# The skip term u * D of a Mamba layer: from a diagonal matmul on TensorE to one more VectorE instruction per tile

## The chip, the cores and the metric

The kernel runs on one core of one Trainium2 chip. The metric is the device time of one execution in microseconds (us). The engines are TensorE (PE in the profile; its weight loads are PEld), VectorE (DVE), ScalarE (ACT), GpSimd (POOL) and SyncE (SP), which issues most DMAs.

## The reference, cut to what matters

Four layers run one after the other: an attention block, a mixture of experts with SwiGLU, a Mamba block, and a linear mixture of experts. The change is in the Mamba block, over 8 batches of 512 tokens with 512 inner channels and 16 states:

```
u  = silu(conv(xi))                       # per channel d
dA = exp(dt * A);  dBu = dt * u * B       # per channel and state
h_t = dA_t * h_{t-1} + dBu_t
y_t = sum over the 16 states of h_t * C_t
y  = y + u * Dp                           # the skip term; Dp is one number per channel
y  = y * silu(z)
out = y @ W_out
```

## The kernel before, in words

The Mamba phase (`mamba_phase`) works on a tile `v` of 128 channels by 512 tokens; there are 4 tiles in each of 8 batches, so 32 tiles. Each tile has 8 units `q`, and a unit is two of the 16 states. So the phase is a row of 256 units, and the program of each engine walks the same list of slots, one unit in each:

- ACT makes `dA` of unit s+1 in PSUM (`da_ps`, two buffers) with two exponentials (L1818, L1819), after a copy of one column (L1817).
- POOL makes `dbu` of unit s+2 (L1769).
- DVE runs the recurrence of unit s as one scan over 128x1024 elements. For 5 of 8 units it scans in place in PSUM (L1902) and multiplies by C itself (L1908, giving `hc`). For the 3 units named in `POOL_PAIRS` it scans into SBUF (L1900), and POOL multiplies by C (L1775, giving `hp`).
- PE adds the two states of the unit into the tile's sum `y_ps` (two PSUM buffers) with matmuls by the identity (L1953). An fp32 matmul stands in the trace as two MATMUL records. Ahead of the first unit of a tile PE first multiplies `u` by a diagonal matrix `diag_d` that holds Dp (L1950); this opens the sum.

Between the units a schedule written out by hand (`SCHEDULE`, 32 slots to a batch) puts the other work: the projections `xi` and `z`, the convolution, `xd`, `dt`, the transposes `tr` and the output matmuls `out` of this or the next batch. PE does a task in its slot, ACT two slots later, DVE three slots later, POOL four. Each engine does all of it in program order, and a task cannot overtake.

The task `final` (L1911 to L1914, four to a batch) closes a tile: DVE waits for the tile's sum and for `silu(z)`, and multiplies the two into `u`. Its semaphore `yg_ready` frees the buffer of `y_ps` for the next tile but one, and after the fourth tile it lets PE start `out`. The task `dt` on DVE is a chain of three instructions, each waiting for the one before: L1932 (a scalar_tensor_tensor that reads and writes PSUM), L1934, L1936. The task `silu_u` on ACT (L1850) reads 128x2048 elements between two loads of a function table.

The diagonal matrices are made earlier, in the second layer (`moe_swiglu_phase`), by DVE: `diag` for the convolution (L1137) and `diag_d` (L1141, four instructions). They and the weights lie in memory behind a stretch of `ABOVE` words that the earlier layers use.

Of the kernel before, what the change touches and what calls it, by code (L numbers as in the profile page):

```python
# [7 lines left out]
ALU = mybir.AluOpType  # L8
# [5 lines left out]
P = 128  # L14
# [1058 lines left out]

class LayerWeights:

    ABOVE = 42240
    BIAS_AT, SCALE_AT, HI_AT, LO_AT, DIAG_AT = 22, 31, 34, 36, 41

    def __init__(self, nc, sem):
        with ExitStack() as ctx:  # L1080
            sb = lambda name, shape, dt=F32: ctx.enter_context(nc.sbuf_tensor("lw_" + name, shape, dt))
            sb("below", [P, self.ABOVE])
            self.ident = sb("ident", [P, P])
            self.cols = sb("cols", [P, 4, 9])
            self.lnc = sb("lnc", [P, 2, 2])
            self.a_neg = sb("a_neg", [P, ND, DS])
            self.xd_one = sb("xd_one", [XR, 1])
            self.diag = sb("diag", [P, ND, 4, P])
            self.diag_d = sb("diag_d", [P, ND, P])
            self.wi_hi, self.wi_lo = (sb(f"wi_{s}", [P, 2, 2 * DI], F32R) for s in ("hi", "lo"))  # L1090
            self.wo = sb("wo", [P, ND, D])
            self.wx = sb("wx", [P, ND, XR])
            self.wdt = sb("wdt", [DTR + 1, DI])
            self.raw = sb("raw", [P, 2, 2 * DI])
        self.loaded, self.bias_made, self.cols_set, self.scaled, self.hi_done = (sem("lw_" + q) for q in ("loaded", "bias_made", "cols_set", "scaled", "hi_done"))
# [39 lines left out]
    def diagonal(self, dve, d, k):  # L1135

        dve.tensor_scalar(self.diag[:, d, k, :], self.ident[:, :], self.cols[:, d, k:k + 1], None, ALU.mult)  # L1137

    def diagonal_d(self, dve, d):

        dve.tensor_scalar(self.diag_d[:, d, :], self.ident[:, :], self.cols[:, d, 6:7], None, ALU.mult)  # L1141


def moe_swiglu_phase(nc, sem, A, x_io, route, experts, layer):
# [4 lines left out]
    with ExitStack() as ctx:  # L1149
# [34 lines left out]
        with nc.Block() as block:  # L1184
# [52 lines left out]
            @block.vector  # L1237
            def _(dve):
                for t in SLOTS:
                    if (k := expert(t, Experts.LOWER)) is not None:  # L1240
                        experts.lower_parts(dve, k)
                    if (q := tile(t + 1)) is not None:
                        dve.wait_ge(S["hi_ready"], q + 1)
                        if t == layer.BIAS_AT + 8:
                            layer.take_bias(dve, t_ps[:, 0, 2 * P:])
                        dve.tensor_tensor(xsT_lo[:, q % 2, :, :], t_ps[:, 0, 0:2 * P].rearrange("p (k t) -> p k t", k=2), xsT_hi[:, q % 2, :, :],
                                          ALU.subtract).then_inc(S["lo_ready"], 1)
                    if (q := tile(t)) is not None:
                        dve.wait_ge(S["silu_ready"], q + 1)
                        dve.tensor_tensor(g[:, q % 2, :], g[:, q % 2, :], y_ps[:, q % 2, 1, 0:F], ALU.mult).then_inc(S["g_ready"], 1)  # L1250
                    if (q := tile(t - 1)) is not None:
                        dve.wait_ge(S["gT_hi_ready"], q + 1)
                        dve.tensor_tensor(gT_lo[:, q % 2, 0:2, :], gT_in(0, 2), gT_hi[:, q % 2, 0:2, :], ALU.subtract)
                        dve.tensor_tensor(gT_lo[0:96, q % 2, 2, :], gT_in(2, 3), gT_hi[0:96, q % 2, 2, :], ALU.subtract).then_inc(S["gT_lo_ready"], 1)
                    if (q := tile(t - 2)) is not None:
                        dve.wait_ge(S["o_ready"], q + 1)
                        dve.wait_ge(xs_loaded[q % XS], 16 * (q // XS + 1))
                        if q > 2:
                            sum_landed(dve, q - 3)
                        dve.tensor_scalar(o[:, q % 3, :], o_ps[:, q % 2, 0:D], xs[:, q % XS, D + 1:D + 2], None, ALU.mult).then_inc(S["o_scaled"], 1)  # L1260
                    if 0 <= t - layer.SCALE_AT < 2:
                        layer.scale(dve, t - layer.SCALE_AT)
                    if 0 <= t - layer.LO_AT < 4:
                        layer.lower(dve, t - layer.LO_AT)
                    if 0 <= t - layer.DIAG_AT < 8:
                        d, k = divmod(2 * (t - layer.DIAG_AT), 4)
                        layer.diagonal(dve, d, k)
                        layer.diagonal(dve, d, k + 1)
                    if 0 <= t - layer.DIAG_AT - 8 < ND:
                        layer.diagonal_d(dve, t - layer.DIAG_AT - 8)  # L1270

            @block.tensor
            def _(pe):
# [369 lines left out]
def mamba_phase(nc, sem, A, layer, x_in, x_out):  # L1643

    with ExitStack() as ctx:
        sb = lambda name, shape, dt=F32: ctx.enter_context(nc.sbuf_tensor("mb_" + name, shape, dt))
        ident, cols, a_neg, xd_one, diag, diag_d = layer.ident, layer.cols, layer.a_neg, layer.xd_one, layer.diag, layer.diag_d
        wi_hi, wi_lo, wo, wx, wdt = layer.wi_hi, layer.wi_lo, layer.wo, layer.wx, layer.wdt
        fix = sb("fix", [P, 4])
        zero1 = sb("zero1", [P, 1])  # L1650
# [20 lines left out]

        names = """prep a_exp x_stored const_set x_loaded stats_done var_ready a_made ln_done rs_ready
                   newton norm_ready h_ready f_ready hT_hi_ready z_ready u_ready scr_written ex_steps ex_ready dt_steps dtu_ready
                   da_ready dbu_ready scan_done hc_ready hp_ready y_summed yg_ready"""
        S = {q: sem("mb_" + q) for q in names.split()}
        f_used = [sem(f"mb_f_used{r}") for r in range(2)]
        bb_loaded, cb_loaded = ([sem(f"mb_{q}_loaded{r}") for r in range(NP)] for q in ("bb", "cb"))
# [46 lines left out]
        with nc.Block() as block:  # L1724
# [159 lines left out]
            def _(dve):  # L1884
# [5 lines left out]
                for s in SLOTS:  # L1890
# [18 lines left out]
                    for kind, i, m in tasks(s - 3):  # L1909
                        if kind == "final":  # L1910
                            v = ND * m + i  # L1911
                            dve.wait_ge(S["y_summed"], tile_summed[v])
                            dve.wait_ge(S["z_ready"], m + 1)
                            dve.tensor_tensor(u[:, m % 2, i, :], y_ps[:, v % 2, :], z[:, v % 5, :], ALU.mult).then_inc(S["yg_ready"], 1)  # L1914
                        if kind == "ln":
                            dve.wait_ge(S["x_loaded"], 16 * (m + 1))
                            wait(dve, S["h_ready"], m)
                            for k in range(4):
                                dve.bn_stats(stats[:, k, :], xin[:, k, :]).then_inc(S["stats_done"], 1)
                            dve.wait_ge(S["stats_done"], 4 * m + 4)  # L1920
                            for k in range(4):
                                last = dve.bn_aggr(mv[:, k, :], stats[:, k, :])
                            last.then_inc(S["var_ready"], 1)
                        if kind == "tr":
                            f, used = filled(dve, "tr", i, m)
                            dve.wait_ge(S["hT_hi_ready"], 2 * m + i + 1)
                            dve.tensor_tensor(hT_lo[:, i, :], f, hT_hi[:, i, :], ALU.subtract).then_inc(used, 1)
                        if kind == "dt":
                            v = ND * m + i
                            dve.wait_ge(S["ex_ready"], v + 1)  # L1930
                            f, used = filled(dve, "dt", i, m)
                            dve.scalar_tensor_tensor(f, f, -1.0, ex[:, :], ALU.add, ALU.subtract).then_inc(S["dt_steps"], 1)  # L1932
                            dve.wait_ge(S["dt_steps"], 2 * v + 1)
                            dve.tensor_tensor(f, lg[:, :], f, ALU.subtract).then_inc(S["dt_steps"], 1)  # L1934
                            dve.wait_ge(S["dt_steps"], 2 * v + 2)
                            dve.tensor_tensor(dt[:, i % 2, :], f, dt[:, i % 2, :], ALU.add).then_inc(used, 1)  # L1936
                        if kind == "out":
                            f, used = filled(dve, "out", i, m)
                            r_2 = res[:, m % 3, 2 * i:2 * i + 2, :]
                            dve.tensor_tensor(r_2, f.rearrange("p (a c) -> p a c", a=2), r_2, ALU.add).then_inc(used, 1)  # L1940

            @block.tensor
            def _(pe):
                for s in SLOTS:
                    for q in sums_at(s):
                        v = q // NP
                        src = hp[:, turn(q) % 3, :, :] if by_pool(q) else hc[:, turn(q) % 2, :, :]
                        if q == tile_first[v]:
                            wait(pe, S["yg_ready"], v - 1)
                            pe.matmul(y_ps[:, v % 2, :], diag_d[:, v % ND, :], u[:, v // ND % 2, v % ND, :], start=True, stop=False)  # L1950
                        multiplied(pe, q)
                        for j in range(2):
                            last = pe.matmul(y_ps[:, v % 2, :], ident[:, :], src[:, j, :], start=False, stop=(q == tile_last[v] and j == 1))  # L1953
                        last.then_inc(S["y_summed"], 1)
                    for kind, i, m in tasks(s):
                        whole = kind.removesuffix("_a")
# [126 lines left out]
```

## Time and profile before

| | |
|---|---|
| median of 3 runs | 2299.26 us (2295.93 to 2300.35) |
| the profiled execution: its time, its span | 2300.35 us, 2298.6 us |
| the Mamba phase's units in the trace | from 1081.7 us to 1985 us |
| mean granted TensorE clock | 0.909 |

The span is from the first to the last instruction, so 1.75 us of the execution lie outside it. A clock of 1.00 is 2.4 GHz and 0.50 is 1.2 GHz; a value in between is a mean over a stretch. "Idle before" in a row is the time that the engine did nothing ahead of the instruction, with what ended the wait.

### The profile page before, as it was taken

What the parts mean: (1) busy time and instruction counts of PE and PEld (TensorE: products, weight loads), DVE (VectorE), ACT (ScalarE), POOL (GpSimd) and SP (SyncE); (2) the same over time, 40 slices, a digit from 0 to 9 for tenths busy, and PEclk for the clock granted to TensorE, in tenths of its full rate; (3) what the DMA queues carried; (4) which work ended last, traced back from release to release, by engine and by line L of the source; (5) the groups of instructions that cost most, each with busy time, mean ns of one, the idle gap of its engine ahead of it and who ended that gap; (6) DMA issues with size and microseconds to landing.
All of it is one profiled execution on the core that took longest, in us unless ns stands there. A gap on an engine that the chain in (4) does not pass through costs nothing. (4 is left out here: it accounts for less than half of the span.)

```text
span 2298.6 us, 32626 instructions
## 1 busy us (share of the span) xinstructions
PE 1941.0 (84%) x9846; PEld 1136.6 (49%) x9846; DVE 1694.2 (74%) x2406; ACT 1198.6 (52%) x2466; POOL 1430.1 (62%) x1164
## 2 busy tenths in 40 slices
PE   2499999999873999947989898989898987569998
PEld 1234444444433999933444444444444433257776
DVE  4488777787744656522999999999999999655654
ACT  1066666666652433325676767676767574223222
POOL 7334435543342444422999999999999999444444
PEclk9699989898876999978999999999999999879999
DMA  3554444453143544424040404040404040101110
GB/s 81 103 110 101 103 96 108 111 124 100 51 153 127 100 70 75 76 39 157 0 148 19 148 19 148 19 148 19 148 19 148 10 148 9 60 7 37 36 36 19
DMA packets 231216, 185.57 MB, mean 81 GB/s; under 512 B 148729, under 2 KB 201601, under 8 KB 231058
## 3 DMA queue, kind: packets, MB, share of 16 engines
q1 hardware_dynamic: 216178, 162.61, 25.1%
q0 software_dynamic: 13296, 17.77, 4.4%
q10 hardware_dynamic: 1584, 3.24, 0.4%
q8 instruction: 80, 1.31, 0.2%
q14 instruction: 78, 0.64, 0.1%
HBM read 134.07 MB, written 49.49 MB: 80 GB/s over the span
## 5 line engine op out<-in xcount | busy, mean ns | idle before, releaser
L1769 POOL TENSOR_TENSOR mb_dbu<-mb_dtu,mb_bbc 128x1024 f32<-128x1024 f32 x256 | 600.4, 2361 | 41.8 <-DVE mb_hp L1900 29.6
L473 ACT ACTIVATE ex_plain<-at_t_ps 128x512 f32<-128x512 f32 x512 | 289.4, 595 | 185.9 <-PE at_t_ps L851 180.7
L1902 DVE TENSOR_TENSOR_SCAN mb_da_ps<-mb_da_ps,mb_dbu 128x1024 f32<-128x1024 f32 x160 | 365.3, 2283 | 12.6 <-ACT mb_da_ps L1819 12.6
L1953 PE MATMUL mb_y_ps<-mb_hc,lw_ident 128*128 128x512 f32 x640 | 323.9, 631 | 57.2 <-DVE mb_hc L1908 57.2
L610 DVE TENSOR_REDUCE at_mx<-at_s_ps 128x2 f32<-128x1024 f32 x256 | 310.8, 1219 | 51.4 <-PE at_s_ps L860 49.1
L860 PE MATMUL at_s_ps<-ex_w 48*128 48x512 f32 x512 | 228.1, 507 | 38.4 <-DVE at_mx L610 24.9
L851 PE MATMUL at_t_ps<-ex_w 64*128 64x512 f32 x512 | 221.7, 490 | 12.6 <-ACT ex_plain L473 6.7
L1953 PEld LDWEIGHTS mb_y_ps<-mb_hc,lw_ident 128*128 128x128 f32 x640 | 123.7, 199 | 215.7 <-issue 127.0
L1775 POOL TENSOR_TENSOR mb_hp<-mb_hp,mb_cbc 128x1024 f32<-128x1024 f32 x96 | 226.6, 2361 | 0.0
L1211 POOL DMA_INDIRECT x<-m_o,m_xs x71 | 113.7, 1602 | 172.8 <-DMA x<-m_o,m_xs 111.5
L1900 DVE TENSOR_TENSOR_SCAN mb_hp<-mb_da_ps,mb_dbu 128x1024 f32<-128x1024 f32 x96 | 218.8, 2279 | 2.5 <-ACT mb_da_ps L1819 2.5
L1908 DVE TENSOR_TENSOR mb_hc<-mb_da_ps,mb_cbc 128x1024 f32<-128x1024 f32 x160 | 196.0, 1225 | 18.3 <-DVE mb_da_ps L1902 0.5
L1817 ACT ACTIVATE mb_da_ps<-mb_zero 128x1 f32<-128x1 f32 x256 | 43.3, 169 | 289.0 <-DVE mb_hc L1908 240.2
L1953 PE MATMUL mb_y_ps<-mb_hp,lw_ident 128*128 128x512 f32 x384 | 190.9, 621 | 0.0
L851 PEld LDWEIGHTS at_t_ps<-ex_w 64*128 64x128 f32 x512 | 87.6, 195 | 172.7 <-ACT ex_plain L473 127.9
L1818 ACT ACTIVATE mb_da_ps<-mb_dt,lw_a_neg 128x512 f32<-128x512 f32 x256 | 172.5, 674 | 0.1
L1819 ACT ACTIVATE mb_da_ps<-mb_dt,lw_a_neg 128x511 f32<-128x511 f32 x256 | 171.8, 671 | 0.0
L1300 PE MATMUL m_y_ps<-ex_w,m_xsT_hi 128*128 x568 | 156.8, 337 | 0.0
L1415 POOL TENSOR_TENSOR m_odd<-m_odd,m_odd_in 128x256 f32<-128x256 f32 x96 | 70.8, 738 | 133.3 <-ACT m_odd_in L1473 130.0
L871 PE MATMUL at_o_ps<-ex_plain 128*32 128x512 f32 x1024 | 146.7, 646 | 0.1
L422 POOL CAST at_qk_hi<-at_qk 128x512 fp32r<-128x512 f32 x32 | 19.6, 611 | 185.8 <-DVE at_qk L754 185.8
L860 PEld LDWEIGHTS at_s_ps<-ex_w 48*128 48x128 f32 x512 | 89.6, 198 | 58.7 <-DVE at_mx L610 37.3
(317 smaller groups left out, 4107.7 us busy)
## 6 DMA issues: line engine op xcount, KB each, us to landing
mb_bbc<-mb_scr SPq DMA_DIRECT2D x64, 512.0 KB, 5.4
mb_cbc<-mb_scr SPq DMA_DIRECT2D x64, 512.0 KB, 4.7
ex_w<-at_scr SPq DMA_DIRECT2D x384, 64.0 KB, 2.3
m_xs<-rt_rows SPq DMA_DIRECT2D x71, 129.0 KB
at_scr<-at_qk_hi SPq DMA_DIRECT2D x32, 256.0 KB
at_scr<-at_qk_lo SPq DMA_DIRECT2D x32, 256.0 KB
at_xin<-in_x SPq DMA_DIRECT2D x32, 128.0 KB, 2.3
ex_plain<-in_x SPq DMA_DIRECT2D x8, 512.0 KB
```

What stands on the lines that cost most here:

```text
L473: act.activation(probs[:, c, h, :], t_ps[:, k % 2, :], ACT.Exp, scale=SCALE).then_inc(exp_done, 1)
L610: dve.tensor_reduce(out, s_ps[:, m % 2, :, :], AX.X, ALU.max).then_inc(max_done, 1)
L851: pe.matmul(t_ps[:, k % 2, :], of_head(kst, r, h, 64, c), of_head(qst, r, h, 64), start=True, stop=True).then_inc(t_ready, 1)
L860: last = pe.matmul(s_ps[:, m % 2, a, :], of_head(qst, u % 4, h + 2 * a, 48, c), of_head(kst, u % 4, h + 2 * a, 48), start=True, stop=True)
L1769: pool.tensor_tensor(dbu[:, q % 3, :, :], dtu_2, bbc[:, 2 * p:2 * p + 2, :], ALU.mult).then_inc(S["dbu_ready"], 1)
L1775: pool.tensor_tensor(hp[:, r, :, :], hp[:, r, :, :], cbc[:, 2 * p:2 * p + 2, :], ALU.mult).then_inc(S["hp_ready"], 1)
L1818: act.activation(da_ps[:, q % 2, 0, :], dt[:, d % 2, :], ACT.Exp, scale=a_neg[:, d, 2 * p:2 * p + 1])
L1819: act.activation(da_ps[:, q % 2, 1, 1:T], dt[:, d % 2, 1:T], ACT.Exp, scale=a_neg[:, d, 2 * p + 1:2 * p + 2]).then_inc(S["da_ready"], 1)
L1900: dve.tensor_tensor_scan(hp[:, t % 3, :, :].rearrange("p j t -> p (j t)"), da, add, 0.0, ALU.mult, ALU.add).then_inc(S["scan_done"], 1)
L1902: dve.tensor_tensor_scan(da, da, add, 0.0, ALU.mult, ALU.add).then_inc(S["scan_done"], 1)
L1908: dve.tensor_tensor(hc[:, t % 2, :, :], da_ps[:, r, :, :], cbc[:, 2 * p:2 * p + 2, :], ALU.mult).then_inc(S["hc_ready"], 1)
L1953: last = pe.matmul(y_ps[:, v % 2, :], ident[:, :], src[:, j, :], start=False, stop=(q == tile_last[v] and j == 1))
```

## The change

The diagonal matmul is removed from PE, and the first identity matmul of a tile opens the sum in its place (`start=True`). The task `final` on DVE gets a scalar_tensor_tensor ahead of its multiply: `y_ps = u * Dp + y_ps`, in place in PSUM, with Dp read as a column `cols[:, i, 6:7]`. The multiply then waits for it on a new semaphore, `y_used`. `diag_d` and the four instructions that fill it go away, and `ABOVE` grows by 256 words, so that what lies behind it moves by 1 KB.

```diff
-    ABOVE = 42240
+    ABOVE = 42496
...
-            self.diag_d = sb("diag_d", [P, ND, P])
...
-    def diagonal_d(self, dve, d):
-
-        dve.tensor_scalar(self.diag_d[:, d, :], self.ident[:, :], self.cols[:, d, 6:7], None, ALU.mult)
...
-                    if 0 <= t - layer.DIAG_AT - 8 < ND:
-                        layer.diagonal_d(dve, t - layer.DIAG_AT - 8)
...
                             dve.wait_ge(S["y_summed"], tile_summed[v])
                             dve.wait_ge(S["z_ready"], m + 1)
+                            dve.scalar_tensor_tensor(y_ps[:, v % 2, :], u[:, m % 2, i, :], cols[:, i, 6:7], y_ps[:, v % 2, :], ALU.mult, ALU.add).then_inc(S["y_used"], 1)
+                            dve.wait_ge(S["y_used"], v + 1)
                             dve.tensor_tensor(u[:, m % 2, i, :], y_ps[:, v % 2, :], z[:, v % 5, :], ALU.mult).then_inc(S["yg_ready"], 1)
...
                         if q == tile_first[v]:
                             wait(pe, S["yg_ready"], v - 1)
-                            pe.matmul(y_ps[:, v % 2, :], diag_d[:, v % ND, :], u[:, v // ND % 2, v % ND, :], start=True, stop=False)
                         multiplied(pe, q)
                         for j in range(2):
-                            last = pe.matmul(y_ps[:, v % 2, :], ident[:, :], src[:, j, :], start=False, stop=(q == tile_last[v] and j == 1))
+                            last = pe.matmul(y_ps[:, v % 2, :], ident[:, :], src[:, j, :], start=(q == tile_first[v] and j == 0), stop=(q == tile_last[v] and j == 1))
```

## Rows read from the trace of the kernel before

**Rows 1.** The page: busy time of each engine, and DVE over 40 slices of the span.

```profile
PE 1941.0 (84%) x9846; PEld 1136.6 (49%) x9846; DVE 1694.2 (74%) x2406; ACT 1198.6 (52%) x2466; POOL 1430.1 (62%) x1164
...
DVE  4488777787744656522999999999999999655654
```

**Rows 2.** Busy time by stretches of the Mamba phase: one of eight, and their sum.

```profile
1212.00:1324.00 112.00, 102.08 (x263) 49.61 (x263) 107.52 (x79) 76.24 (x146) 106.66 (x55) 0.95 0.25 86
...
sum 884.00, PE 789.64 PEld 375.88 DVE 847.64 ACT 581.78 POOL 843.22; mean PE 98.70 PEld 46.99 DVE 105.96 ACT 72.72 POOL 105.40
```

**Rows 3.** Groups by line, 1080 to 2090 us: busy, mean ns of one, idle before.

```profile
L1769 POOL TENSOR_TENSOR mb_dbu<-mb_dtu,mb_bbc 128x1024 f32<-128x1024 f32 x254 | 595.7, 2361 | 41.7 <-DVE mb_hp L1900 29.6 <-DVE mb_da_ps L1902 10.7
...
L1950 PE MATMUL mb_y_ps<-mb_u,lw_diag_d 128*128 128x512 f32 x64 | 34.4, 618 | 0.0
...
L1914 DVE TENSOR_TENSOR mb_u<-mb_y_ps,mb_z 128x512 f32<-128x512 f32 x32 | 21.4, 669 | 6.4 <-PE mb_y_ps L1953 6.4
```

**Rows 4.** Waits of DVE, 1100 to 1985 us: total, times, longest.

```profile
DVE mb_da_ps L1902 <- ACT mb_da_ps L1819: 12.1, 8, 1.7
DVE mb_u L1914 <- PE mb_y_ps L1953: 2.6, 4, 1.4
...
DVE mb_hc L1908 <- PE mb_y_ps L1953: 0.4, 1, 0.4
```

**Rows 5.** DVE in order of time: a `final` and a `dt` (start, duration).

```profile
1229.86 0.66 DVE L1914 TENSOR_TENSOR mb_u<-mb_y_ps,mb_z 128x512 f32<-128x512 f32 x1
1230.44 2.29 DVE L1902 TENSOR_TENSOR_SCAN mb_da_ps<-mb_da_ps,mb_dbu 128x1024 f32<-128x1024 f32 x1
...
1236.17 0.67 DVE L1932 SCALAR_TENSOR_TENSOR mb_f_ps<-mb_f_ps,mb_ex 128x512 f32<-128x512 f32 x1
1236.88 0.70 DVE L1934 TENSOR_TENSOR mb_f_ps<-mb_lg,mb_f_ps 128x512 f32<-128x512 f32 x1
1237.61 0.69 DVE L1936 TENSOR_TENSOR mb_dt<-mb_f_ps,mb_dt 128x512 f32<-128x512 f32 x1
1238.22 2.29 DVE L1902 TENSOR_TENSOR_SCAN mb_da_ps<-mb_da_ps,mb_dbu 128x1024 f32<-128x1024 f32 x1
```

**Rows 6.** Groups of DVE by line and form, whole span, with a column scalar.

```profile
L1542 DVE SCALAR_TENSOR_TENSOR m_x<-m_o_ps,m_comb,m_x 128x256 f32<-128x256 f32 x128 | 61.7, 482 | 37.5 <-PE m_o_ps L1613 33.9
...
L754 DVE TENSOR_SCALAR at_qk<-at_f_ps,at_bqk 128x512 f32<-128x512 f32 x32 | 23.9, 748 | 26.8 <-PE at_f_ps L886 26.7
...
L1932 DVE SCALAR_TENSOR_TENSOR mb_f_ps<-mb_f_ps,mb_ex 128x512 f32<-128x512 f32 x32 | 21.8, 682 | 33.2 <-ACT mb_lg L1881 33.2
...
L1141 DVE TENSOR_SCALAR lw_diag_d<-lw_ident,lw_cols 128x128 f32<-128x128 f32 x4 | 1.1, 275 | 0.0
```

**Rows 7.** DVE in order of time: the second layer, and the fourth.

```profile
925.27 0.52 DVE L1250 TENSOR_TENSOR m_g<-m_g,m_y_ps 128x352 f32<-128x352 f32 x1 [1.58 <-ACT m_g L1228]
...
926.63 0.27 DVE L1141 TENSOR_SCALAR lw_diag_d<-lw_ident,lw_cols 128x128 f32<-128x128 f32 x1
...
2020.86 2.29 DVE L1056 TENSOR_TENSOR m_work<-m_work,m_order 128x32 f32<-128x32 f32 x1
...
2030.08 0.19 DVE L1056 TENSOR_TENSOR m_work<-m_work,m_order 128x32 f32<-128x32 f32 x1
```

**Rows 8.** PE in order of time, 1255 to 1271 us.

```profile
1257.53 1.13 PE L1950 MATMUL mb_y_ps<-mb_u,lw_diag_d 128*128 128x512 f32 x2
...
1270.46 1.50 PE L1953 MATMUL mb_y_ps<-mb_hc,lw_ident 128*128 128x512 f32 x2 [3.22 <-DVE mb_hc L1908]
```

**Rows 9.** Seven us from where PE starts again: busy times, then PE's clock, DMA.

```profile
1270.40:1277.40 7.00, 6.94 (x15) 3.46 (x16) 5.62 (x4) 6.90 (x9) 7.00 (x5) 0.76 0.00 1
1384.40:1391.40 7.00, 6.93 (x12) 3.87 (x13) 5.62 (x4) 6.90 (x9) 7.00 (x5) 0.56 0.00 0
...
1613.70:1620.70 7.00, 6.94 (x19) 3.23 (x20) 5.62 (x4) 6.90 (x9) 7.00 (x5) 1.00 0.00 1
```

**Rows 10.** DVE in order of time: `final` instructions that waited for PE.

```profile
1287.56 0.69 DVE L1914 TENSOR_TENSOR mb_u<-mb_y_ps,mb_z 128x512 f32<-128x512 f32 x1 [0.41 <-PE mb_y_ps L1953]
...
1402.81 0.69 DVE L1914 TENSOR_TENSOR mb_u<-mb_y_ps,mb_z 128x512 f32<-128x512 f32 x1 [1.41 <-PE mb_y_ps L1953]
...
1988.79 0.69 DVE L1914 TENSOR_TENSOR mb_u<-mb_y_ps,mb_z 128x512 f32<-128x512 f32 x1 [3.79 <-PE mb_y_ps L1953]
```

More of the change, by code:

```diff
@@ L1646, in mamba_phase @@
         sb = lambda name, shape, dt=F32: ctx.enter_context(nc.sbuf_tensor("mb_" + name, shape, dt))
-        ident, cols, a_neg, xd_one, diag, diag_d = layer.ident, layer.cols, layer.a_neg, layer.xd_one, layer.diag, layer.diag_d
+        ident, cols, a_neg, xd_one, diag = layer.ident, layer.cols, layer.a_neg, layer.xd_one, layer.diag
         wi_hi, wi_lo, wo, wx, wdt = layer.wi_hi, layer.wi_lo, layer.wo, layer.wx, layer.wdt
@@ L1673, in mamba_phase @@
                    newton norm_ready h_ready f_ready hT_hi_ready z_ready u_ready scr_written ex_steps ex_ready dt_steps dtu_ready
-                   da_ready dbu_ready scan_done hc_ready hp_ready y_summed yg_ready"""
+                   da_ready dbu_ready scan_done hc_ready hp_ready y_summed y_used yg_ready"""
         S = {q: sem("mb_" + q) for q in names.split()}
```

## Prediction, made before the changed kernel was run

> **What bounds the kernel now.** Read the page first. Over the whole span PE is the busiest engine and DVE stands well behind it [rows 1]. That share is an average over four layers, and it misleads here. The DVE line by slices shows a run of nines in the stretch that the change touches. So the next view is busy time by stretches of the Mamba phase [rows 2]. In each full stretch of 112 us DVE is busy for 106 to 108 us, POOL for 105 to 107, PE for about 102. Three engines look nearly full, and busy time alone does not tell which one the others wait for.
>
> The waits of DVE do [rows 4]. In 885 us DVE waits 12.1 us for ACT, in eight waits of at most 1.7 us, and 2.6 + 0.4 = 3.0 us for PE. Beyond that it runs one instruction into the next; the rest of its unbusy time is its own hand-over between two dependent instructions. POOL, by contrast, sat idle 41.7 us, and what ended that idle time was DVE's scans [rows 3]. PE too waits for DVE (3.22 us in [rows 8], ended by `hc`). So in this phase DVE sets the pace, the others hang on it, and 1 us more of DVE work costs 1 us unless it falls into one of those few waits.
>
> **What is removed.** The 64 records of L1950 are 32 fp32 matmuls, busy 34.4 us together, 1.07 us each [rows 3]. They leave an engine that is not the limit. They can give back at most what DVE waits for PE: 3.0 us [rows 4]. The four instructions that fill `diag_d`, 275 ns each, 1.1 us [rows 6], ran in the second layer on a DVE that waits about 1.6 us for ACT in each step there [rows 7]; they were hidden by that wait and their removal gives nothing (1.1 us at most). Moving the weights by 1 KB issues nothing; I price it at nothing, and no row bounds it more closely.
>
> **What is added.** DVE gets 32 scalar_tensor_tensor instructions of 128x512, and each is followed by a wait for itself. Nothing in the trace is exactly that, but two rows are close. L1932 has the same operation, size and memories (PSUM and SBUF in, PSUM out) and a constant as its scalar: 682 ns [rows 6]. L754 has the size and a scalar read from a column, from PSUM: 748 ns. L1542 is the same operation with a column scalar on half the elements, 482 ns. A column instead of a constant thus seems to cost some 65 ns, and I take 0.75 us for the instruction.
>
> The wait comes on top. In the `dt` chain the next instruction starts 0.71 us after L1932 started, though L1932 lasted 0.67 us: 0.04 us more [rows 5]. The multiply of `final` behind it then no longer starts under the tail of the scan. Before, the next scan follows 0.58 us after its start; L1936, which stands behind such a wait, holds 0.61 us. That is 0.03 us more. Per tile: 0.75 + 0.04 + 0.03 = 0.82 us, and 32 x 0.82 = 26.2 us. From below, by L1932's own step: 0.71 + 0.03 = 0.74, so 23.7 us. From above, as two instructions of the size of L1542: 0.96 + 0.07 = 1.03, so 33.0 us. I take 26.2, since L754 has the full size.
>
> The Trainium skill, in "VectorE: DVE Perf Modes", section "The DRAIN you can't avoid", says that a semaphore after each VectorE instruction costs nothing beyond the pipeline's flush. The rows disagree a little: 0.71 us with the wait against 0.58 to 0.61 us without one [rows 5]. By the page, an estimate: 0.75 less some 0.1 of overlap, 0.65 us a tile, 21 us in all.
>
> **Who is behind the new wait.** Behind `final` on DVE stands the next scan, and behind that every other engine; that is the 0.82 us. `yg_ready` comes 0.82 us later, but PE needs it for a buffer eight units later, for `z` a whole batch later, and for `out` in the next slot, where PE has its own waits to spare. The last `final` waits 3.79 us for PE [rows 10], then nothing hides it: it is one of the 32.
>
> **Where a stall goes.** DVE waited for PE mainly in one place, at `final` of the third tile of a batch. Ahead of it PE has a gap of 3.22 us [rows 8] and then a burst (`z`, `xd`, `z` and the sums). In the seven us from its restart the mean granted clock was 0.76, 0.56 or 1.00 [rows 9], which is 3.4, 6.2 or 0 us at 1.2 GHz; of the five full batches three had 0.76, one 0.56, one 1.00. At half rate half of that time is lost: 1.7, 3.1 or 0 us. The `final` behind it waited about 0.4 us after a 0.76, 1.41 us (and an `hc` another 0.4) after the 0.56, and not at all after the 1.00 [rows 4, 10]. So PE has about 1.3 us to spare there at full clock.
>
> The removed matmul does not help in that burst: it stands ahead of the gap [rows 8]. PE comes to the gap up to 1.07 us earlier, and the unit that ends it comes up to 0.82 us later, so the gap grows from 3.2 to as much as 5.1 us. I expect a half-rate stretch after every gap, of the long kind in two batches of five: 3 x 0.4 + 2 x 1.8 = 4.8 us against 3.0 now, so +1.8 us. Ends: none at all, -3.0 us; all long, 5 x 1.8 - 3.0 = +6.0 us.
>
> **Sum.** 26.2 + 1.8 = 28.0 us. The profiled execution took 2300.35 us, 1.1 us above the median; from the median, 2299.3 + 28.0 = 2327.3 us, +1.2%.
>
> **Rivals.**
> - *The clock, wider.* Longer gaps let PE fall to 1.2 GHz in every batch and for longer. With all five long it is 26.2 + 6.0, 2331.5 us. If a burst ran at half rate for twice the longest stretch, 12.4 us, it would lose 6.2 - 1.3 = 4.9 us a batch, 24.5 - 3.0 = 21.5 us, and the time would be 2347 us. For it: [rows 9] show the fall after gaps of only 3.2 us. Against: at 0.56 the clock was back inside seven us. The Trainium skill, "TensorE: Matmul & The Clock Gate", section "HAM oscillation — how this bites in real kernels", describes this: an array that waits between bursts starts each burst at the low clock. The rows agree in four of five cases (0.76 or 0.56, one 1.00). Chance 0.12.
> - *The waits swallow the new work.* All of DVE's 15.1 us of waits for ACT and PE vanish: 26.2 - 15.1 = 11.1, 2310.4 us. Against: the waits for ACT are eight of 1.7 us, one a batch, behind `silu_u` and its table loads. ACT starts that work when DVE hands it a buffer, some units after the nearest `final`, so both shift together. Chance 0.05; no measurable change would need 21.6 us or more to vanish, 0.02.
> - *POOL holds the new instruction.* A 128x32 instruction of DVE took 2.29 us in the fourth layer and 0.19 us at another time [rows 7], with POOL at work on 128x1024 elements. If each new instruction were held for half of POOL's 2.36 us [rows 3], it would be 1.18 x 32 = 38 us more, 2365 us. Against: L1542, with PSUM in and a column scalar, has a mean of 482 ns over 128, beside a working POOL; and L1932 and L1914 keep to 0.66 to 0.70 us with POOL busy all the time. Chance 0.03.
> - *PE is the limit after all, and the kernel gets faster.* PE is the busiest engine of the page, and its work falls by 34.4 us: with that on the path the time would be 2265 us. It decides only if DVE's waits for PE exceed the 26.2 us that DVE gets more; they are 3.0 us [rows 4]. Chance 0.02.
>
> **How the numbers follow.** The forecast has a chance of 0.76, with its own range from 23.7 - 3.0 = 20.7 us (2320) to 26.2 + 6.0 = 32.2 us (2331). The price of two half-sized instructions, 33.0 + 1.8 = 34.8 us, reaches 2334, and the runs of the kernel before differ by some 2 us from their median downward. So 2318 to 2334 holds the time 8 times in 10 or more; what is left out are the wide clock case, the absorbed and the held instruction. By 0.2%, 4.6 us, which is about what a measurement of this kernel tells from no change: faster 0.02, within it 0.02, slower 0.96.
>
> **What the profile after will show.** DVE: 32 new rows of 128x512 at 0.68 to 0.75 us, the multiply 0.71 to 0.79 us behind each, the next scan 0.61 us behind that. The first to the last unit takes 27 to 29 us more; the other three layers stay within 2 us. DVE's waits for ACT stay near 12 us. PE's busy time falls by 30 to 34 us and its waits for `hc` grow by about 60 us. At the third `final` of each batch a wait of 0.4 to 1.8 us stands, with a clock under 1.00 in the seven us after PE's restart. The prediction is wrong if the step of the new instruction is not 0.7 to 0.8 us, or if DVE's waits move by more than 6 us.

## The result and the profile after

The change makes the kernel slower: 2332.94 us (median of 4 runs, 2326.86 to 2336.49) against 2297.6 us (4 runs, 2289.27 to 2300.35), +35.3 us. The ratio is 1.0157, with a 95% interval of 1.0122 to 1.0192. The forecast was 2327.3 us, in a range of 2318 to 2334 us.

The profiled execution took 2329.79 us, with a span of 2327.8 us, 29.2 us more than the span of the kernel before. To see where they come from, cut both spans at two instructions: the start of the first scan and the end of the last multiply by C. This is called "the stretch" from here on; it holds all 256 units.

| us | before | after | difference |
|---|---|---|---|
| ahead of the stretch | 1081.71 | 1073.64 | -8.1 |
| the stretch | 903.3 | 939.6 | +36.3 |
| behind it | 313.6 | 314.5 | +0.9 |

The stretch alone is longer by 36.3 us. The 8.1 us ahead of it are not the change: in the eight other kernels profiled below the first scan began between 1070.1 and 1076.2 us, also in those that keep `diag_d` and its four instructions. The profiled execution of the kernel before was merely late there. That is why the two spans differ by less than the medians do, and why the lengths of the stretch are compared below and not the spans.

The page after, the lines that answer to [rows 1]:

```profile
PE 1936.5 (83%) x9782; PEld 1132.6 (49%) x9782; DVE 1719.1 (74%) x2434; ACT 1201.9 (52%) x2466; POOL 1431.8 (62%) x1164
...
DVE  4478888886646555505999999999999999655654
```

DVE does 24.9 us more. PE has 64 records fewer, and yet is busy only 4.5 us less, where the removed ones alone were 34.4 us [rows 3]. What is left must run longer.

DVE in order of time, a `final` and a `dt` of the changed kernel, which answer to [rows 5]:

```profile
1225.51 0.73 DVE L1907 SCALAR_TENSOR_TENSOR mb_y_ps<-mb_u,lw_cols,mb_y_ps 128x512 f32<-128x512 f32 x1
1226.27 0.69 DVE L1909 TENSOR_TENSOR mb_u<-mb_y_ps,mb_z 128x512 f32<-128x512 f32 x1
1226.88 2.29 DVE L1895 TENSOR_TENSOR_SCAN mb_da_ps<-mb_da_ps,mb_dbu 128x1024 f32<-128x1024 f32 x1
...
1232.61 0.67 DVE L1927 SCALAR_TENSOR_TENSOR mb_f_ps<-mb_f_ps,mb_ex 128x512 f32<-128x512 f32 x1
1233.32 0.69 DVE L1929 TENSOR_TENSOR mb_f_ps<-mb_lg,mb_f_ps 128x512 f32<-128x512 f32 x1
```

From the start of the new instruction to the next scan it is 1.37 us, where the multiply alone held 0.58 us [rows 5]. That is 0.79 us a tile; 31 of the 32 tiles close inside the stretch, 24.5 us. The new instruction and the multiply as groups (busy, mean ns, idle before), the second answering to [rows 3]:

```profile
L1907 DVE SCALAR_TENSOR_TENSOR mb_y_ps<-mb_u,lw_cols,mb_y_ps 128x512 f32<-128x512 f32 x32 | 23.7, 740 | 17.2 <-PE mb_y_ps L1947 17.2
L1909 DVE TENSOR_TENSOR mb_u<-mb_y_ps,mb_z 128x512 f32<-128x512 f32 x32 | 22.1, 691 | 1.1
```

The waits of DVE in the stretch of the changed kernel (total, times, longest), which answer to [rows 4]:

```profile
DVE mb_y_ps L1907 <- PE mb_y_ps L1947: 13.4, 12, 1.4
DVE mb_da_ps L1895 <- ACT mb_da_ps L1812: 12.7, 9, 1.7
...
DVE mb_hc L1901 <- PE mb_y_ps L1947: 1.5, 6, 0.3
```

The waits for ACT are as before. Those for PE are 13.4 + 1.5 = 14.9 us, against 3.0. So 24.5 + 11.9 = 36.4 us, which is the whole difference. The 24.5 us are the instructions. The question for the experiments is the 11.9 us: why does DVE wait longer for an engine that lost work?

Single instructions of DVE that waited, in two batches of the changed kernel ([rows 10] before):

```profile
1405.42 0.75 DVE L1907 SCALAR_TENSOR_TENSOR mb_y_ps<-mb_u,lw_cols,mb_y_ps 128x512 f32<-128x512 f32 x1 [1.41 <-PE mb_y_ps L1947]
...
1459.51 1.23 DVE L1901 TENSOR_TENSOR mb_hc<-mb_da_ps,mb_cbc 128x1024 f32<-128x1024 f32 x1 [0.26 <-PE mb_y_ps L1947]
...
1464.66 0.75 DVE L1907 SCALAR_TENSOR_TENSOR mb_y_ps<-mb_u,lw_cols,mb_y_ps 128x512 f32<-128x512 f32 x1 [1.13 <-PE mb_y_ps L1947]
...
1524.94 0.76 DVE L1907 SCALAR_TENSOR_TENSOR mb_y_ps<-mb_u,lw_cols,mb_y_ps 128x512 f32<-128x512 f32 x1 [1.38 <-PE mb_y_ps L1947]
```

There are two places in a batch: the third `final` (1405.42 and 1524.94), known from before, and the first `final` (1464.66), which never waited before. Now PE's clock in the seven us from where PE starts again ahead of each, in the changed kernel. The columns are those of [rows 9], the clock is third from the end:

```profile
1267.70:1274.70 7.00, 7.00 (x13) 3.92 (x14) 5.55 (x3) 6.94 (x9) 7.00 (x4) 0.59 0.01 4
1387.30:1394.30 7.00, 6.99 (x13) 3.92 (x14) 5.57 (x3) 6.94 (x9) 7.00 (x4) 0.60 0.00 0
...
1447.20:1454.20 7.00, 7.00 (x21) 5.12 (x22) 6.87 (x5) 2.61 (x6) 6.92 (x4) 0.76 0.00 0
```

And the same seven us ahead of a first `final` in the kernel before:

```profile
1443.00:1450.00 7.00, 6.98 (x24) 4.67 (x25) 6.87 (x5) 2.59 (x6) 6.92 (x4) 1.00 0.00 0
```

Ahead of the third `final` the mean is 0.59 to 0.62, about 5.6 us at 1.2 GHz, in each of the five full batches; before it was 1.00 to 0.56. Ahead of the first it fell from 1.00 to 0.76 in the same five batches. PE's gaps in front of the two, in order of time:

```profile
1387.31 3.78 PE L1947 MATMUL mb_y_ps<-mb_hc,lw_ident 128*128 128x512 f32 x4 [4.07 <-DVE mb_hc L1901]
...
1447.20 3.54 PE L1983 MATMUL mb_f_ps<-lw_wo,mb_u 128*128 128x256 f32 x8 [2.31 <-DVE mb_dt L1931]
```

The first gap was 3.22 us [rows 8] and is 4.07 us; the second stands in front of an output product that waits for the `dt` chain. It was 0.4 to 1.8 us in the kernel before and is 2.3 to 2.4 us now. The burst behind it holds the same matmuls in both kernels. From PE's restart to the end of the tile's last matmul it took 15.74 us before (from 1443.02 us) and takes 17.42 us now (from 1447.20 us), 1.68 us more. The reading is that an idle PE falls to 1.2 GHz, does its next burst late, and DVE, already the limit, waits for it. The length of the gap alone does not decide it: in the first batch of the changed kernel a gap of 2.38 us was followed by a mean of 1.00 and no wait. So far the reading is only argued.

### The profile page after: what moved, and what is told of

Read it like the earlier page. It is cut to its first block and busy times, and to the rows that moved or that the text cites. A ratio compares the mean times of both kernels' runs of the same rounds, so it can differ in the third digit from the quotient of the medians.

```text
span 2327.8 us, 32556 instructions
## 1 busy us (share of the span) xinstructions
PE 1936.5 (83%) x9782; PEld 1132.6 (49%) x9782; DVE 1719.1 (74%) x2434; ACT 1201.9 (52%) x2466; POOL 1431.8 (62%) x1164
## 5 line engine op out<-in xcount | busy, mean ns | idle before, releaser
L1947 PE MATMUL mb_y_ps<-mb_hc,lw_ident 128*128 128x512 f32 x640 | 331.8, 644 | 77.3 <-DVE mb_hc L1901 77.3
L1895 DVE TENSOR_TENSOR_SCAN mb_da_ps<-mb_da_ps,mb_dbu 128x1024 f32<-128x1024 f32 x160 | 365.2, 2283 | 12.7 <-ACT mb_da_ps L1812 12.7
L851 PE MATMUL at_t_ps<-ex_w 64*128 64x512 f32 x512 | 222.2, 492 | 11.9 <-ACT ex_plain L473 6.5
L1947 PEld LDWEIGHTS mb_y_ps<-mb_hp,lw_ident 128*128 128x128 f32 x384 | 77.9, 205 | 82.8 <-issue 79.3
```

Source lines behind the costliest of these rows:

```text
L851: pe.matmul(t_ps[:, k % 2, :], of_head(kst, r, h, 64, c), of_head(qst, r, h, 64), start=True, stop=True).then_inc(t_ready, 1)
L1895: dve.tensor_tensor_scan(da, da, add, 0.0, ALU.mult, ALU.add).then_inc(S["scan_done"], 1)
```

## The experiments

Eight kernels ran, in two groups, each beside 17 runs of the kernel before (medians 2291.2 and 2292.0 us). "Stretch" and "waits for PE" are from each kernel's profile, measured as above, without the last `final`.

| kernel | stretch, us | DVE waits for PE, us | ratio of times to before (95%) |
|---|---|---|---|
| before | 903.3 | 3.0 | 1 |
| changed | 939.6 | 14.9 | 1.0157 (1.0122 to 1.0192) |
| matmul put back as a dummy | 930.6 | 6.2 | 1.0115 (1.0098 to 1.0132) |
| matmul dropped only | 906.2 | 5.6 | 1.0012 (1.0001 to 1.0023) |
| changed, first gap filled | 928.1 | 3.9 | 1.0100 (1.0085 to 1.0116) |
| changed, both gaps filled | 924.5 | 0.3 | 1.0097 (1.0073 to 1.0121) |
| changed, constant scalar | 938.6 | 16.1 | 1.0150 (1.0134 to 1.0167) |
| changed, multiply later | 919.3 | 5.6 | 1.0068 (1.0045 to 1.0092) |
| before, first gap filled | 900.0 | 0.0 | 0.9989 (0.9975 to 1.0002) |
| before, three moves | 885.0 | 0.0 | 0.9922 (0.9900 to 0.9945) |

**Each half of the change alone.** First the changed kernel with the matmul's work back on PE. Its result is thrown away by the next matmul, which opens the sum.

```diff
                             wait(pe, S["yg_ready"], v - 1)
+                            pe.matmul(y_ps[:, v % 2, :], ident[:, :], u[:, v // ND % 2, v % ND, :], start=True, stop=True)
```

> The changed kernel, with the removed matmul's work put back on TensorE as a matmul of the same size by the identity whose result the next matmul overwrites; VectorE is as in the changed kernel. Measured by the stretch from the first scan to the end of the last multiply by C: 903.3 us in the kernel before, 939.6 us in the changed one, of which 24.5 us are the new instructions and 11.9 us more waits of VectorE for TensorE (14.9 against 3.0, the last final apart). Theory clock: TensorE's gaps grew because its matmul went away and VectorE got slower, and it starts its bursts at 1.2 GHz more often; with the matmul back part of the gaps close, the waits for TensorE fall to 3 to 8 us and the stretch is 928 to 933 us. Rival structure: the waits come from y_ps being held longer and the sum's start being later, whatever the clock; then putting work back in front of the sum leaves them at 15 us or raises them, 940 us or more. Rival chance: the pattern of the clock in one execution is luck; any value.

Measured: 930.6 us, waits for PE 6.2 us. PE has more work than in the changed kernel and DVE waits 8.7 us less for it. That excludes the rival by which the later start of the sum makes DVE wait. The waits at the first `final` are gone; its gap is 1.4 to 2.0 us long, against 2.3, and the burst behind it runs at 1.00 in all five full batches.

The third `final` of this kernel shows the clock at work with all else equal. In each of the five full batches PE has the same gap of 4.0 us and then the same work. The mean clock of the seven us from its restart goes back and forth between 0.76, where the `final` waits 0.45 us, and 0.59, where it waits 1.4 us and an `hc` another 0.2 us. One of each:

```profile
1383.60:1390.60 7.00, 7.00 (x15) 3.31 (x16) 5.56 (x3) 6.94 (x9) 7.00 (x4) 0.76 0.00 0
1500.80:1507.80 7.00, 7.00 (x13) 3.92 (x14) 5.56 (x3) 6.94 (x9) 7.00 (x4) 0.59 0.00 1
```

Next the other half, PE's part alone; the skip term is left out of the result.

```diff
-                            pe.matmul(y_ps[:, v % 2, :], diag_d[:, v % ND, :], u[:, v // ND % 2, v % ND, :], start=True, stop=False)
...
-                            last = pe.matmul(y_ps[:, v % 2, :], ident[:, :], src[:, j, :], start=False, stop=(q == tile_last[v] and j == 1))
+                            last = pe.matmul(y_ps[:, v % 2, :], ident[:, :], src[:, j, :], start=(q == tile_first[v] and j == 0), stop=(q == tile_last[v] and j == 1))
```

> The kernel before with the diagonal matmul taken away and nothing put in its place: the skip term u * D is left out of the result. Only TensorE's part of the change. Theory clock: no gain, the gaps of TensorE grow and so do the waits of VectorE for it, from 3.0 to between 3 and 8 us; the stretch is 903 to 908 us, the time that of the kernel before or up to 5 us more. Rival: TensorE's 34 us of work count, at least where VectorE waits for it: the waits fall to nothing, the stretch is 900 us or less. If it is as in the forecast of the prediction (stall +1.8 us), 905 us.

Measured: 906.2 us, waits for PE 5.6 us. Taking 34 us of matmuls away from PE and adding nothing makes the stretch 2.9 us longer and the kernel 0.12% slower. The waits of DVE in it:

```profile
DVE mb_u L1914 <- PE mb_y_ps L1952: 5.3, 5, 1.4
...
DVE mb_hc L1908 <- PE mb_y_ps L1952: 0.3, 1, 0.3
```

Removal alone adds 2.6 us of waits, the DVE instruction alone 3.2 (6.2 - 3.0), both together 11.9. They do not add up. The first gap is 4.0 to 4.1 us in both of these kernels, as in the changed one, but only some of the bursts behind it are of the long kind (means of 0.56 to 0.80). The second gap is 1.2 to 2.0 us in their full batches, once 2.4, and the burst behind it runs at 1.00 each time. Only with both halves of the change is the first burst of the long kind in all five, and only then does the second start at the low clock.

**The gaps filled.** In slot 21 of a batch PE adds a unit and then does the projection `z`. In this kernel `z` goes first, into the gap in which PE waits for that unit. The work and the result are the same.

```diff
-                for s in SLOTS:
+                def add_units(s):
                     for q in sums_at(s):
...
+                def do_tasks(s):
                     for kind, i, m in tasks(s):
...
+                for s in SLOTS:
+                    for part in (do_tasks, add_units) if s % NU in (21,) else (add_units, do_tasks):
+                        part(s)
```

> The changed kernel; on TensorE, in slot 21 of each batch, the projection z runs ahead of the sums instead of behind them, so that it fills the gap of 4.1 us in which TensorE waits for the multiply by C. Theory clock: with the gap filled the burst behind it runs at 2.4 GHz, the waits at the third final (0.4 to 1.4 us, five long ones, 7.8 us in all with those of the first batch and the last) go away, those at the first final (1.13 + 0.26 us, five times) stay; the stretch is 931 to 934 us. Rival structure: the order of work ahead of the sums only makes them later; the stretch is 940 us or more.

Measured: 928.1 us, waits for PE 3.9 us. All of the waits at the third `final` are gone. I had expected the five waits at the first `final` to stay, but only three stand there now, 3.4 us in all, and an `hc` waits twice, 0.5 us; so the stretch is 3 us below the lower end expected.

These waits are the plainest view of the cause. PE waits for `dt` ahead of the output product in all six batches, 2.38 us in five and 1.98 us in one, and the work and its order are the same. In three of them the mean clock behind the gap is 0.76 to 0.78, and DVE waits 1.12 to 1.13 us at the first `final`; in the other three it is 1.00, and DVE does not wait. One batch of each kind, both with a gap of 2.38 us: PE's clock, and DVE's new instruction.

```profile
1325.10:1332.10 7.00, 7.00 (x21) 4.71 (x22) 6.87 (x5) 2.62 (x6) 6.92 (x4) 0.76 0.00 0
1443.10:1450.10 7.00, 6.96 (x24) 4.67 (x25) 6.87 (x5) 2.57 (x6) 6.92 (x4) 1.00 0.00 0
```

```profile
1342.56 0.76 DVE L1907 SCALAR_TENSOR_TENSOR mb_y_ps<-mb_u,lw_cols,mb_y_ps 128x512 f32<-128x512 f32 x1 [1.13 <-PE mb_y_ps L1947]
...
1459.23 0.73 DVE L1907 SCALAR_TENSOR_TENSOR mb_y_ps<-mb_u,lw_cols,mb_y_ps 128x512 f32<-128x512 f32 x1
```

So the wait comes with the low clock, and not with the gap or the order. What decides whether PE falls to 1.2 GHz in a given gap stays open. Filling the second gap as well:

```diff
+                for s in SLOTS:
+                    if s % NU == 21:
+                        do_tasks(s)
+                    add_units(s)
+                    if s % NU == 5:
+                        do_tasks(s - 1)
+                    if s % NU not in (4, 21):
+                        do_tasks(s)
```

> The changed kernel with both bursts of TensorE's work reordered: z ahead of the sums in slot 21, as in the run of that name, and the third output product of a batch (slot 4, which waits for VectorE's dt with a gap of 2.3 us ahead of it) behind the sums of slot 5. Theory clock: both gaps that send TensorE to 1.2 GHz in front of a tight stretch are gone or short, VectorE waits for TensorE 0 to 2 us, and only the instructions remain: 903.3 - 3.0 + 24.5 = 924.8 us for the stretch, up to 927. Rival: what the first reordering left (3.9 us) is work and not clock; it stays, 928 us.

Measured: 924.5 us, where 924.8 was expected. PE's clock in seven us ahead of the third `final` in two batches and of the first in one, and the waits:

```profile
1383.70:1390.70 7.00, 5.96 (x14) 2.12 (x15) 5.46 (x3) 6.94 (x9) 7.00 (x4) 1.00 0.00 0
1616.80:1623.80 7.00, 6.92 (x12) 2.57 (x13) 5.64 (x4) 6.88 (x9) 7.00 (x4) 0.76 0.00 1
...
1448.30:1455.30 7.00, 6.99 (x17) 3.16 (x18) 6.76 (x5) 2.23 (x5) 6.96 (x4) 1.00 0.00 0
```

```profile
DVE mb_da_ps L1895 <- ACT mb_da_ps L1812: 12.6, 9, 1.7
DVE mb_hp L1893 <- ACT mb_da_ps L1812: 2.5, 1, 2.5
DVE mb_y_ps L1907 <- PE mb_y_ps L1947: 0.3, 1, 0.3
```

The 14.9 us of waits become 0.3. Ahead of the first `final` the clock is 1.00 in all six batches. Ahead of the third it is 1.00 in three of the full batches and 0.76 in two, and DVE waits in none: the gap in slot 21 is not closed altogether (1.8 us are left), but `z` no longer stands in the burst behind it. So the new order acts in two ways, by the clock and by work taken out of the burst, and does not show by itself that the clock is the cause. That is shown by two kernels above, the one with the dummy and the one with the first gap filled: in each the waits follow the clock from batch to batch while gap and order stay the same. With PE out of the way the stretch is 24.5 us longer than the 900.0 us of the kernel before without its waits for PE (below), which is what the instructions cost. The timed ratio, 1.0097, agrees: 22 us.

**The price of the instruction: its scalar.** The column is replaced by a constant; every entry of D is 1.0 here, and D is not read.

```diff
-                            dve.scalar_tensor_tensor(y_ps[:, v % 2, :], u[:, m % 2, i, :], cols[:, i, 6:7], y_ps[:, v % 2, :], ALU.mult, ALU.add).then_inc(S["y_used"], 1)
+                            dve.scalar_tensor_tensor(y_ps[:, v % 2, :], u[:, m % 2, i, :], 1.0, y_ps[:, v % 2, :], ALU.mult, ALU.add).then_inc(S["y_used"], 1)
```

> The changed kernel with the constant 1.0 as the scalar of the new instruction in place of the column of D (all of D is 1.0 in these inputs; the kernel leaves out reading it). Theory: a column costs what 740 ns against 682 ns show, some 60 ns of each instruction and nothing else, so 0.67 to 0.69 us each and the stretch 1.5 to 2.5 us shorter, 937 to 938 us, if the clock's pattern stays. Rival: the length is set by the pattern of TensorE's clock, which takes up such small savings: the stretch stays at 939.6 us with waits for TensorE that much longer.

```profile
L1907 DVE SCALAR_TENSOR_TENSOR mb_y_ps<-mb_u,mb_y_ps 128x512 f32<-128x512 f32 x31 | 21.2, 683 | 13.5 <-PE mb_y_ps L1947 13.5
L1927 DVE SCALAR_TENSOR_TENSOR mb_f_ps<-mb_f_ps,mb_ex 128x512 f32<-128x512 f32 x31 | 21.1, 682 | 0.0
```

The instruction takes 683 ns, just as L1927 does, against 740 ns with a column (the row of the changed kernel above). So a column costs 57 ns. Of the 1.8 us saved (31 x 57 ns) 1.2 went into longer waits for PE, 16.1 us against 14.9; the stretch is 1.0 us shorter; the 0.4 us between these is not accounted for. Both theories hold in part.

**The price of the wait.** The multiply runs behind the next unit's scan, so that nothing depends on the instruction just before it. The list `late` is emptied after each scan.

```diff
+                late = []
+
+                def multiply():
+                    while late:
+                        v, m, i = late.pop()
+                        dve.wait_ge(S["y_used"], v + 1)
+                        dve.tensor_tensor(u[:, m % 2, i, :], y_ps[:, v % 2, :], z[:, v % 5, :], ALU.mult).then_inc(S["yg_ready"], 1)
...
                             dve.tensor_tensor_scan(da, da, add, 0.0, ALU.mult, ALU.add).then_inc(S["scan_done"], 1)
+                            multiply()
...
-                            dve.wait_ge(S["y_used"], v + 1)
-                            dve.tensor_tensor(u[:, m % 2, i, :], y_ps[:, v % 2, :], z[:, v % 5, :], ALU.mult).then_inc(S["yg_ready"], 1)
+                            late.append((v, m, i))
```

> The changed kernel with the multiply of final put behind the next unit's scan, so that nothing waits for the new instruction at once. It prices the new wait. Theory hand-over: an instruction that depends on the one before it costs some 0.1 us more than one that does not, and this arrangement avoids one such hand-over at final (0.1 us) and one between the scan and its own multiply by C (2.39 us from scan to multiply against 2.20 us to an independent instruction: 0.19 us); some 0.3 us for each of 32 tiles, 9 to 10 us in all, if the waits for TensorE stay at 15 us: 929 to 931 us. Rival: the wait costs nothing, only the 0.19 us count, 6 us: 933 to 934 us. Rival clock: the pattern of TensorE's clock takes up the saving and the stretch stays within 2 us of 939.6.

Measured: 919.3 us, 20.3 us less than the changed kernel. DVE in order of time:

```profile
1226.10 0.73 DVE L1917 SCALAR_TENSOR_TENSOR mb_y_ps<-mb_u,lw_cols,mb_y_ps 128x512 f32<-128x512 f32 x1
1226.74 2.29 DVE L1903 TENSOR_TENSOR_SCAN mb_da_ps<-mb_da_ps,mb_dbu 128x1024 f32<-128x1024 f32 x1
1228.94 0.67 DVE L1888 TENSOR_TENSOR mb_u<-mb_y_ps,mb_z 128x512 f32<-128x512 f32 x1
1229.53 1.21 DVE L1910 TENSOR_TENSOR mb_hc<-mb_da_ps,mb_cbc 128x1024 f32<-128x1024 f32 x1
```

From the new instruction to the multiply by C it is 3.43 us; in the changed kernel the same four instructions take 3.76 us (0.76 + 0.61 + 2.39). That is 0.33 us a tile, 10.2 us for 31, of which 0.12 us lie at the new instruction (0.76 to a dependent one, 0.64 to an independent one) and about 0.19 us between the scan and its multiply. The other 9.2 us are waits for PE, 5.6 against 14.9 us, which I had not expected to fall: the second gap is 1.7 us here, the burst behind it runs at 1.00, and the waits at the first `final` are gone. About 0.9 us is not accounted for. So the new wait costs 0.12 us in each tile, 3.8 us in all.

**The kernel before, with what was learned.** `z` first in slot 21, and nothing else; the edit is the one shown above, on the kernel before.

> The kernel before with z ahead of the sums in slot 21. Theory clock: its 3.0 us of waits for TensorE all stand behind that gap and go: 900 to 901 us against 903.3. Rival: the order costs elsewhere, 903 us or more.

Measured: 900.0 us, no wait for PE at all, as expected. Here too the order acts in both ways: the mean clock behind the first gap is 1.00 in three of the five full batches and 0.76 in two, and DVE waits in none. The ratio, 0.9989 (0.9975 to 1.0002), is in line with 3 us of 2292 but does not tell it from nothing. Then three moves at once. Two are those shown above; of the third, the one in the schedule:

```diff
-    11: [("xi", 2, 1), ("ln", 0, 2)], 12: [("xi", 3, 1)], 13: [("z", 0, 1), ("newton", 0, 2)], 14: [("conv_a", 2, 1), ("final", 1, 0), ("rsqrt", 0, 2)],
+    11: [("xi", 2, 1)], 12: [("xi", 3, 1)], 13: [("z", 0, 1)], 14: [("conv_a", 2, 1), ("final", 1, 0)],
...
-    15: [("conv", 2, 1)], 16: [("dt", 3, 0)], 17: [("conv_a", 3, 1), ("norm_r", 0, 2)], 18: [("conv", 3, 1)], 19: [("silu_u", 0, 1)],
-    20: [("norm_h", 0, 2)], 21: [("z", 1, 1)], 22: [("xd", 0, 1), ("final", 2, 0)], 23: [("z", 2, 1)], 24: [("scr", 0, 1), ("bb", 0, 1), ("bb", 1, 1)],
+    15: [("conv", 2, 1)], 16: [("dt", 3, 0)], 17: [("conv_a", 3, 1)], 18: [("conv", 3, 1)], 19: [("silu_u", 0, 1), ("ln", 0, 2)],
+    20: [("newton", 0, 2)], 21: [("z", 1, 1), ("rsqrt", 0, 2)], 22: [("xd", 0, 1), ("final", 2, 0)], 23: [("z", 2, 1), ("norm_r", 0, 2)], 24: [("norm_h", 0, 2), ("scr", 0, 1), ("bb", 0, 1), ("bb", 1, 1)],
```

> The kernel before, without the change, with three moves: z ahead of the sums in slot 21; the multiply of final behind the next unit's scan; and the layer norm's statistics moved from slot 14 to slot 22 on VectorE, into its wait of 1.7 us for ScalarE, with the steps that hang on them (rsqrt, newton, norm_r, norm_h) later. If VectorE sets the pace, as held, each microsecond taken off it counts: 3.0 for the waits for TensorE, 32 x 0.19 = 6.1 for hand-overs hidden, 7 x 1.67 = 11.7 for the filled waits: 903.3 - 20.8 = 882 to 886 us. Rival: ScalarE, GpSimd (858 us busy) or the later normalised input become the limit: 890 us or more.

Measured: 885.0 us, inside what was expected, and a ratio of 0.9922 (0.9900 to 0.9945): 2274.51 us (median of 6 runs) against 2292.04, faster than both kernels. The waits in its stretch, without the 0.5 us at the first scan, as in [rows 4]:

```profile
DVE mb_da_ps L1911 <- ACT mb_da_ps L1819: 4.0, 8, 1.7
DVE mb_hp L1908 <- ACT mb_da_ps L1819: 2.5, 1, 2.5
```

Of the seven waits of 1.7 us for ACT six shrank to 0.3 us and the last stands as it was, so that they fell by 8.2 us and not by 11.7. With 3.0 and 6.1 that makes 17.3 of the 18.3 us gained.

## Why the prediction was right, and where it missed

**DVE sets the pace: right.** The stretch grew by the new instructions and by DVE's waits, 24.5 + 11.9 of 36.3 us, and with the waits removed by the instructions alone (924.5 against 924.8 us). Removing 34.4 us of PE's work gave nothing back; alone it cost 2.9 us.

**The price of an instruction: right.** The forecast was 0.75 + 0.04 + 0.03 = 0.82 us a tile, the trace has 0.79; 26.2 us against 25.3 for 32 tiles. The instruction takes 740 ns (0.75 forecast) and a column costs 57 ns (some 65 forecast). The wait for itself costs 0.12 us when an independent neighbour is the measure, more than the forecast's 0.04, which compared L1932 with its own duration; but an instruction's duration overlaps the next one's start, and so the sum still came out. The Trainium skill, "VectorE: DVE Perf Modes", section "The DRAIN you can't avoid", has such a semaphore cost nothing extra; here the two orders differ by 0.12 us, and the measurement decides.

**Where a stall goes: the mechanism right, the size wrong.** This is the step that missed: +1.8 us forecast, at most +6.0, and +11.9 measured. The prediction's own sign of error, waits that move by more than 6 us, came true. Two things were wrong in it. It let the gap grow to as much as 5.1 us, where it is 4.07 us, but took three of five stretches at the low clock to be of the short kind; all five had a mean of about 0.6 and cost 1.34 to 1.41 us each. And it looked at one gap only: the gap ahead of the output product grew too, from at most 1.8 to 2.3 us, and made the first `final` wait 1.13 us and an `hc` 0.26 us in five batches, 7.0 us in all. The prediction had no term for that gap; of PE at `out` it says only that it "has its own waits to spare". The rival "The clock, wider" named the mechanism, though not the second place, and the result lies between its two prices, 2331.5 and 2347 us. The Trainium skill, "TensorE: Matmul & The Clock Gate", section "HAM oscillation — how this bites in real kernels", says that matmul bursts behind waits for DMA start at the low clock. The trace shows the same behind waits for DVE, in the ten stretches counted here, but not after every gap of that length: 2.38 us in the first batch were followed by a mean of 1.00.

That the measured time still lies in the range is in part luck. What the prediction held to happen, the instructions at 26.2 us and the stall at its worst, ended at 2331 us. The range reached 2334 us for another reason, an instruction priced like two half-sized ones, and that did not happen.

**The other rivals.** The waits for ACT did not swallow anything: 12.7 us after. POOL did not hold the new instruction, 740 ns on average with POOL busy. PE was not the limit: DVE waited 14.9 us for it in 939.6.

**The lines to look for.** Right: the durations on DVE, the waits for ACT, the wait at the third `final`. Wrong: the first to the last unit was to take 27 to 29 us more and took 36.3; PE's busy time was to fall by 30 to 34 us and fell by 4.5, since what is left ran longer (PE's mean clock over the stretch fell from 0.95 to 0.93); PE's waits for `hc` were to grow by about 60 us and grew from 57.2 to 77.3; the other layers were to stay within 2 us and were 8.1 us apart ahead of the stretch, by the execution and not by the change.

The total of +28.0 us missed the measured +35.3 by 7.3 us, of which 10.1 are the stall term, and 0.9 the other way the instructions. The rest, 1.9 us, is the difference between medians and the one profiled execution.

## What to carry to other kernels

In this kernel work taken from an engine that was not the limit gave nothing back, and work given to the one that was cost its full step: price it from the start of one instruction to the start of the next in the trace. Then look at each gap of TensorE that the change makes longer, and at what clock the burst behind it runs: it can be later with less work. Work that is ready and independent may be moved into such a gap, or behind a scan whose own consumer must wait anyway; here both moves made the stretch shorter. A gap that is filled says little about the cause by itself, since the burst behind it has then less to do: look for batches of one kernel that differ in the clock alone.

## What the runs showed of the hardware that was not expected

In the changed kernel the batches fell into step. The third `final` that waits comes at 1285.86, 1405.42, 1524.94, 1644.43 and 1763.92 us, 119.5 us apart each time. With the constant scalar, 0.23 us less DVE work in a batch, it comes at 1281.96, 1401.44, 1520.91, 1640.39 and 1759.86 us: 119.5 us again. In the kernel before the distances vary, 115.3 and 114.0 us between 1287.56, 1402.81 and 1516.85. A reading, which rests on one execution of each of the two kernels and was not tested: once both gaps send PE to 1.2 GHz, the pattern of the clock, not the sum of DVE's work, sets the length of a batch, and small savings on DVE are lost in it. With the multiply later, which saves 0.33 us a tile, the distances were 115.7 and 116.5 us.

The clock also differs where the gap does not: in the kernel before the same gap of 3.2 us was followed by means of 1.00, 0.76 and 0.56 in one execution [rows 9].
